# Post-norm transformer layer on eight cores: quantizing the attention output in the projection loop instead of in a pass of its own

### What does this kernel compute?

```python
# per batch element: T=2048, D=1024, 16 heads, I=2816
scores = einsum('bqhd,bkhd->bhqk', q, k) * scale * exp(-alpha * |i - j|)
y  = softmax(scores) @ v @ Wo.T + bo
x1 = layernorm(x + y)

def fp4_quant_dequant(x):                     # blocks of 16 along the last dim
    xb = x.reshape(..., n // 16, 16)
    scale = maximum(max(abs(xb)) / 6.0, 1e-12)
    xn = xb / scale
    return GRID[searchsorted(MID, abs(xn))] * sign(xn) * scale

xq = fp4_quant_dequant(x1)
h  = silu(xq @ q(w_gate).T) * (xq @ q(w_up).T)
out = layernorm(x1 + q(h) @ q(w_down).T)
```

### Which lines change?

The normalized tile is quantized right behind its normalization, in the tail of the projection loop, and stored as bf16 to a new scratch tensor through GpSimd's queue, with two staging buffers. The float32 store stays. The next stage loads bf16 and only transposes. One quantization now covers one tile (1024 columns, two halves of 512) instead of two tiles (2048 columns, two halves of 1024).

```diff
@@ -77,6 +77,7 @@
     x1_dram = nc.dram_tensor("x1_scr", [T, D], F32, kind="Internal").ap()
     wdq_dram = nc.dram_tensor("wdq_scr", [D, I_FF], BF16, kind="Internal").ap()
     wgq_dram = nc.dram_tensor("wgq_scr", [I_FF, D], BF16, kind="Internal").ap()
+    x1q_dram = nc.dram_tensor("x1q_scr", [T, D], BF16, kind="Internal").ap()
     hqT_dram = nc.dram_tensor("hqT_scr", [NTT, 128, I_FF], BF16, kind="Internal").ap()
 
     dbg = {}
@@ -101,6 +102,7 @@
         tD = [Sem(nc, es, "tDa"), Sem(nc, es, "tDb")]
         dXR = [Sem(nc, es, "dXRa"), Sem(nc, es, "dXRb"), Sem(nc, es, "dXRc")]
         dXS = [Sem(nc, es, "dXSa"), Sem(nc, es, "dXSb"), Sem(nc, es, "dXSc")]
+        dXQ = [Sem(nc, es, "dXQa"), Sem(nc, es, "dXQb")]
         dOS = [Sem(nc, es, "dOSa"), Sem(nc, es, "dOSb")]
         dWQ = [Sem(nc, es, "dWQa"), Sem(nc, es, "dWQb")]
         dHS = [Sem(nc, es, "dHSa"), Sem(nc, es, "dHSb")]
@@ -593,6 +595,21 @@
                 add_vals = {}
                 store_vals = {}
                 sq_vals = {}
+                xq_vals = {}
+                p3_es = ExitStack()
+                p3_sb = lambda n, sh, dt: p3_es.enter_context(nc.sbuf_tensor(n, sh, dt))
+                p3xn = p3_sb("p3xn", [128, 1024], F32)
+                p3c1 = p3_sb("p3c1", [128, 1024], BF16)
+                p3c2 = p3_sb("p3c2", [128, 1024], BF16)
+                p3cc = p3_sb("p3cc", [128, 1024], BF16)
+                p3m = p3_sb("p3m", [128, 1024], I8)
+                p3r = p3_sb("p3r", [128, 64], F32)
+                p3s = p3_sb("p3s", [128, 64], F32)
+                x1qo = p3_sb("x1qo", [128, 2 * 1024], BF16)
+                qd = {"r": p3r.ap(), "s": p3s.ap(), "xn": p3xn.ap(),
+                      "c1": p3c1.ap(), "c2": p3c2.ap(), "cc": p3cc.ap(),
+                      "m": p3m.ap()}
+                x1q_rt = x1q_dram.rearrange("(t p) d -> p t d", p=128)
 
                 def p3_head(tt):
                     s3 = tt % 3
@@ -667,12 +684,25 @@
                     p.do("scalar", lambda e, tt=tt, s3=s3: e.dma_start(
                         out=x1_rt[:, tt, :], in_=raa[:, s3, :]), dXS[s3], 16)
                     store_vals[tt] = dXS[s3].n
+                    g2 = tt % 2
+                    p.wait("vector", sA, sA.n)
+                    if tt >= 2:
+                        p.wait("vector", dXQ[g2], xq_vals[tt - 2])
+                    for st in quant_stages(raa[:, s3, :], D, qd,
+                                           x1qo.ap()[:, g2 * 1024:(g2 + 1) * 1024]):
+                        st()
+                    p.wait("gpsimd", sV, sV.n)
+                    p.do("gpsimd", lambda e, tt=tt, g2=g2: e.dma_start(
+                        out=x1q_rt[:, tt, :],
+                        in_=x1qo.ap()[:, g2 * 1024:(g2 + 1) * 1024]), dXQ[g2], 16)
+                    xq_vals[tt] = dXQ[g2].n
 
                 p3_head(0)
                 for tt in range(1, NTT):
                     p3_head(tt)
                     p3_tail(tt - 1)
                 p3_tail(NTT - 1)
+                p3_es.close()
                 if debug:
                     for s_ in dXS:
                         p.wait("gpsimd", s_)
@@ -694,13 +724,14 @@
             x1qTa = x1qT.ap().rearrange("p (c t) -> p c t", t=T)
             x1_rt = x1_dram.rearrange("(t p) d -> p t d", p=128)
 
-            with nc.sbuf_tensor("x1sl", [128, 2 * 2 * D], F32) as x1sl, \
-                 nc.sbuf_tensor("x1q", [128, 2 * 2 * D], BF16) as x1q:
-                x1sla = x1sl.ap().rearrange("p (q t d) -> p q t d", q=2, d=D)
-                x1qa = x1q.ap().rearrange("p (q t d) -> p q t d", q=2, d=D)
+            with nc.sbuf_tensor("x1qb", [128, 2 * 2 * D], BF16) as x1qb:
+                x1qa = x1qb.ap().rearrange("p (q t d) -> p q t d", q=2, d=D)
+                x1q_rt4 = x1q_dram.rearrange("(t p) d -> p t d", p=128)
                 for s_ in dXS:
                     p.wait("sync", s_)
                     p.wait("scalar", s_)
+                for s_ in dXQ:
+                    p.wait("sync", s_)
                 ps_tp4 = nc.psum_tensor("ps_tp4", [128, 2048], BF16)
                 ps_tp4t = ps_tp4.__enter__()
                 x1q_reads = [0, 0]
@@ -710,19 +741,15 @@
                     p.wait("sync", sT, x1q_reads[par])
                     p.wait("sync", dS, dS.n)
                     p.do("sync", lambda e, sl=sl, par=par: e.dma_start(
-                        out=x1sla[:, par, :, :],
-                        in_=x1_rt[:, 2 * sl:2 * sl + 2, :]), dS, 16)
-                    p.wait("vector", dS, dS.n)
-                    p.wait("vector", sT, x1q_reads[par])
-                    emit_quant(x1sl.ap()[:, par * 2 * D:(par + 1) * 2 * D], 2 * D, qb,
-                               x1q.ap()[:, par * 2 * D:(par + 1) * 2 * D])
-                    p.wait("tensor", sV, sV.n)
+                        out=x1qa[:, par, :, :],
+                        in_=x1q_rt4[:, 2 * sl:2 * sl + 2, :]), dS, 16)
+                    p.wait("tensor", dS, dS.n)
                     x1q_reads[par], x1qT_done = emit_pe_tp(
                         [(x1qTa[:, j, 2 * sl * 128:(2 * sl + 2) * 128],
                           [x1qa[:, par, t2, j * 128:(j + 1) * 128] for t2 in range(2)])
                          for j in range(NCT)], ps_tp4t)
                     if debug:
-                        p.wait("gpsimd", sV, sV.n)
+                        p.wait("gpsimd", dS, dS.n)
                         p.do("gpsimd", lambda e, sl=sl, par=par: e.dma_start(
                             out=dbg["d_x1q"].rearrange("(t p) d -> p t d", p=128)[:, 2 * sl:2 * sl + 2, :],
                             in_=x1qa[:, par, :, :]), dG, 16)
```

### What does the profiler show before the change?

The page is one execution under the profiler, slowest core; times in us unless marked ns, Lnnn a source line. Parts: engine busy times, 40 slices in busy tenths (PEclk is TensorE's granted clock), DMA queues, the critical chain, the costliest instruction groups (busy, mean ns, idle before and its releaser), DMA issues.

```text
span 3236.7 us, 26072 instructions; the slowest of 8 cores (3218.6 to 3236.7 us)
## 1 busy us (share of the span) xinstructions
PE 1552.0 (48%) x7186; PEld 544.2 (17%) x7186; DVE 2218.9 (69%) x3256; ACT 980.6 (30%) x892; POOL 31.3 (1%) x53
## 2 busy tenths in 40 slices
PE   5776454545455555555630010000046666663398
PEld 2332111111111111111210000000022222221243
DVE  2005877788777787776368878888868888888233
ACT  1223444444444444444331111111112222222022
POOL 0000000000000000000000000000000000000000
PEclk9887667666665766666865555555568888887599
DMA  5110000000000000000531011111100111111344
GB/s 78 26 26 23 23 19 23 18 23 19 23 18 23 16 20 17 14 20 4 149 124 39 26 65 39 39 39 39 39 1 22 39 39 45 39 39 39 122 172 156
DMA packets 91551, 141.19 MB, mean 44 GB/s; under 512 B 59666, under 2 KB 59666, under 8 KB 91410
## 3 DMA queue, kind: packets, MB, share of 16 engines
q1 hardware_dynamic: 76290, 90.76, 9.1%
q0 software_dynamic: 10512, 31.99, 4.1%
q10 hardware_dynamic: 4608, 16.78, 1.3%
HBM read 104.35 MB, written 36.18 MB: 43 GB/s over the span
## 4 chain that ended last, share of the span: by engine, by line
DVE 49%; PE 20%; issue 13%; ACT 9%; DMA 6%; DVEq 1%; SPq 1%; ACTq 0%; POOL 0%; POOLq 0%
DVE SDr L524 13%; ACT PT L536 5%; PE ps_o L922 5%; DVE qc L188 4%; DVE qxn L158 4%; DVE qr L151 4%; PE ps_q L328 4%; PE ps_av L472 2%; DVE qc L178 2%; DVE qc L185 2%; DVE qm L183 2%; DVE qc L160 2%; PE ps_tp L216 2%; PE ps_q L348 2%; DVE qm L173 2%
## 5 line engine op out<-in xcount | busy, mean ns | idle before, releaser
L524 DVE TENSOR_TENSOR SDr<-ps_s,Wd 128x512 f32<-128x512 f32 x1024 | 631.5, 682 | 281.0 <-PE ps_s L498 222.0
L536 ACT ACTIVATE PT<-SDr 128x2048 bf16<-128x2048 f32 x256 | 475.1, 1903 | 442.5 <-DVE SDr L524 423.2
L498 PE MATMUL ps_s<-QT,KT 64*128 64x512 bf16 x1024 | 263.4, 505 | 431.6 <-DVE SDr L524 429.5
L164 ACT ACTIVATE qcc<-qc 128x1024 bf16<-128x1024 bf16 (+1 forms) x84 | 99.1, 1180 | 881.8 <-DVE qc L160 881.8
L472 PE MATMUL ps_av<-PT,VV 128*64 128x512 bf16 x1024 | 273.6, 526 | 183.4 <-DVE QT L562 183.4
L816 PE MATMUL ps_g<-wgT,x1qT 128*128 128x512 bf16 (+1 forms) x768 | 215.2, 434 | 179.5 <-DVE hbuf L835 178.9
L216 PE MATMUL ps_tp<-idn,wqo 128*128 128x128 bf16 x352 | 51.8, 291 | 458.7 <-DVE wqo L189 431.1
L479 PE MATMUL ps_d<-PT,ones 128*64 128x512 bf16 x1024 | 269.0, 516 | 0.0
L498 PEld LDWEIGHTS ps_s<-QT,KT 64*128 64x128 bf16 x1024 | 59.3, 97 | 759.8 <-issue 759.7
L822 PE MATMUL ps_u<-wuT,x1qT 128*128 128x512 bf16 (+1 forms) x768 | 185.2, 388 | 0.0
L922 PE MATMUL ps_o<-wdT,hin 128*128 128x512 bf16 x704 | 154.8, 384 | 1.8 <-DMA x1in<-x_scr 1.8
(11 more groups left out here) (110 smaller groups left out, 2100.1 us busy)
## 6 DMA issues: line engine op xcount, KB each, us to landing
awst<-wd SPq DMA_DIRECT2D x16, 704.0 KB
wst<-wu SPq DMA_DIRECT2D x11, 1024.0 KB
hqT_scr<-hqT POOLq DMA_DIRECT2D x16, 704.0 KB, 3.4
hin<-hqT_scr SPq DMA_DIRECT2D x16, 704.0 KB
xres<-x SPq DMA_DIRECT2D x16, 512.0 KB, 4.3
x_scr<-ra ACTq DMA_DIRECT2D x16, 512.0 KB, 2.7
x1sl<-x_scr SPq DMA_DIRECT2D x8, 1024.0 KB
x1in<-x_scr SPq DMA_DIRECT2D x16, 512.0 KB
```

The source lines that it names most:

```text
L498: e.matmul(out=ps.ap()[:, b2 * 512:b2 * 512 + QC], lhsT=KTa[rq0:rq0 + 64, hp, kt * 128:(kt + 1) * 128], rhs=QTa[rq0:rq0 + 64, hp, qc * QC: ...
L524: return e.tensor_tensor(out=SDr.ap()[:, s8 * 512:(s8 + 1) * 512], in0=ps.ap()[:, b2 * 512:b2 * 512 + QC], in1=wd_ap, op=ALU.mult)
L536: e.activation(out=PT.ap()[:, 4 * g * QC:(4 * g + 4) * QC], in_=SDr.ap()[:, r8 * 2048:(r8 + 1) * 2048], func=AF.Exp), sA, 1)
```

### How long did it take before?

| | |
|---|---|
| time, median of 2 runs | 3247.63 us (3235.14 to 3260.13) |
| the profiled execution | 3238.23 us |
| its span on the slowest core | 3236.7 us (cores 3218.6 to 3236.7) |
| granted TensorE clock, mean by core | 0.697 to 0.706 |
| TensorE matmul busy | 1552.0 us, 48% |
| VectorE busy | 2218.9 us, 69% |
| ScalarE busy | 980.6 us, 30% |
| chain that ended last, shares | VectorE 49%, TensorE 20%, issue 13%, ScalarE 9%, DMA 6% |

### What did the forecast say?

VectorE was taken to bound both joined stages. First add at 1571 us plus 336 us of loop gave 1906; store, load and transposes gave 1945 against about 1885, so +60 us: 3308 us, range 3286 to 3330.

### Did it help?

New time over old: 1.0185, so slower.

The kernel after takes 3304.07 us (median of 11 runs, 3299.75 to 3340.03) against 3247.97 us for the kernel before (10 runs): ratio 1.0185, with a 95% interval of 1.0137 to 1.0234. It is slower by some 1.9%, and the interval is clear of 1. The profiled execution spans 3298.2 us on its slowest core (3288.8 to 3298.2), where before it was 3236.7 us.

The account below looks back on a forecast made before the run.

Parts of the forecast that it names:

- VectorE as the limit of both stages: Projection and following stage: VectorE bounds both, busy 50.0 of 97 us in the first, 27.1 us a slice in the second.
- The split at 3.2 us a tile, 51 us in all: Quantization in halves of 512 columns: 14.8 us a tile instead of 11.6, costing 3.2 us a tile, 51 us in all.
- The stop for ScalarE at 2.5 us a tile: Joined loop: VectorE waits for ScalarE's normalized tile, 3.5 us from square to normalization, one filled, 2.5 idle.
- A tile of the loop at 21.0 us: Joined projection loop: 2.5 (add, reduce) + 3.6 (ScalarE) + 14.8 (quantization) = 21 us a tile.
- the forecast 1906: End of the joined loop: from the first add at 1571 us, 2.5 + 15 x 21.0 + 18 = 336 us.
- The unoverlapped store and reload at 7 us, and transposes at 4 us a slice: After the loop: last store and first bf16 load about 7 us, eight slices of transposes 4 us each, end at 1945.
- +60 us: Both joined stages: end at 1945 us against about 1885 before, so 60 us slower.
- The way in which it would have ended not slower: Small quantization at the large one's cost, in VectorE's idle time: 286 us from 1571, 28 us less, 3220 us.
- TensorE's clock, for which the prediction counted nothing: Projection matmuls: under 8 us a tile at half clock, hidden behind 21 us of VectorE; clock already at 1.2 GHz level when quantizing.
- which side of 2%: Whole program: sum just under 2% above before; chances 0.50 within 2%, 0.46 slower by over 2%, 0.04 faster by over 2%.

Follow-up runs that it names:

- The kernel with both edits: The kernel after, with each tile quantized in one piece of 1024 columns and issued one tile later: 3228.62 us, ratio to before 0.9907.

### Why was the prediction right?

The main cause of the slower time: in the joined loop VectorE sets the pace, and the change gives it more to do and a new reason to stop. Quantizing a tile of 1024 columns in two halves of 512, where two tiles had been done in two halves of 1024, makes twice as many operations of half the size. With that alone, in the old place, the two stages took 49.4 us longer (363.8 instead of 314.4 us, program 3303.6 us). And in the new place VectorE waits for ScalarE's normalization of the tile, 43.8 us in 16 tiles; with each quantization issued one tile later that wait was gone and the stages took 40.1 us less than in the changed kernel. The 49.4 us and the wait of 43.8 us are 93.2 us in sum, and the trace shows 61.1 us more, so the move itself saves about 32 us. That this saving is real is shown by the kernel with one piece a tile and the later issue: there the stages took 23.2 us less than before the change, and 8.9 us of new waits for a first square were still in it. By the traces it is for the most part VectorE's old waits, 23.3 us for stores of earlier tiles and 11.9 us for the first reload, less 4.1 us more before the copies of the transposes.

Point by point:

- VectorE as the limit of both stages. Right for the quantization before and for the whole changed loop, in which TensorE waits 14 to 16 us for VectorE's add before each of the last twelve tiles. Wrong for the projection stage before: there VectorE was busy for 50.0 of 97 us, and its adds waited for the stores of earlier tiles. The sum did not suffer, since it counts the new loop from its first add and sets it against the old end as traced. From the last copy into `x1qT` on, both kernels take the same 1352 us, so nothing behind the two stages changed.
- The split at 3.2 us a tile, 51 us in all, worked out from the 512-column operations of the attention stage. Right: 14.80 us a tile instead of 11.6, 50.9 us in eight slices. Of each pair of operations that replaces one, the busy time grows by 0.16 us (2 x 692 - 1225 ns for the multiply, 2 x 427 - 694 for the additions of constants), and 0.1 us more goes into the gap before the extra operation. Twelve such pairs a tile, times 0.26 us, are the 3.1 to 3.2 us. The Trainium skill, page "VectorE: DVE Perf Modes", section on the TRN2 errata, gives a float32 add of two tensors as (N + 151) / 0.96 ns for N columns. By that formula 512 columns take 691 ns and, as an estimate, 1024 take 1224 ns; the 692 and 1225 ns that this trace shows for a float32 multiply agree.
- The stop for ScalarE at 2.5 us a tile. Right in kind, 0.2 us short: the trace has 2.74 us, which over 16 tiles is 4 us.
- A tile of the loop at 21.0 us. Right: nine of the fourteen full turns take 20.9 to 21.0 us, four 21.3, one 21.2. The last quantization ended at 1910.1 us instead of the forecast 1906, as TensorE let VectorE wait 1.5 us for the second tile, and some turns were up to 0.35 us longer than forecast.
- The unoverlapped store and reload at 7 us, and transposes at 4 us a slice. Right: 6.6 and 3.8 us, with all eight slices 2 us less than forecast, which takes back half of what the loop was late. The end of the two stages was put at 1945 us and came at 1946.8, and +60 us stands against +61.1 us by the trace.
- The way in which it would have ended not slower: the cost of the large pieces, run in VectorE's idle time, for a stage 28 us shorter than before. The kernel with both edits is near to that case: 23.2 us shorter than before, program 3228.6 us, ratio 0.9907 (0.9859 to 0.9956). The missing 5 us are more than covered by the 8.9 us for which VectorE waits for the first square when there is no second half to work on.
- TensorE's clock, for which the prediction counted nothing. In the first 97 us the granted clock was 0.64 instead of 0.89, with TensorE busy for 39.4 us of them instead of 70.5, and the sixteen main matmuls of each of the last twelve tiles took 4.9 to 6.5 us, where before most took 3.6. As forecast this cost nothing, since they lie under 21 us of VectorE's work. The kernel with both edits, with the turns at 15.6 us, still has VectorE wait for them only three times, 28.5 us in sum, 26.6 of them before the first add.

The median, 3304 us, is 4 us below the forecast of 3308. That is less than the runs of one kernel differ, and so close a hit is in part luck: the medians lie 56 us apart and the two traced spans 61.5. On which side of 2% the change falls is not settled either, since the interval of the ratio reaches from 1.0137 to 1.0234; the forecast had put this as nearly even, 0.50 against 0.46.

### What carries over to other kernels?

Where an engine is the limit of a stage, price a fused form by the count and the size of its operations, not by the elements: here the same quantization cost 11.6 us a tile in pieces of 1024 columns and 14.8 us in pieces of 512, and that difference times 16, 51 us, was larger than the 32 us that the saved reload and the filled gaps gave. The Trainium skill, page "Perfetto Trace Analysis", section "Optimizing Scalar/DVE Operations", says that grouping into larger operations can improve throughput when the engine is saturated, and the kernel with one piece a tile (43.6 us less) agrees. And work that is moved right behind its producer inherits the producer's latency at each turn; issued one tile later, with a buffer that was there anyway, it cost none (40.1 us less).

### What did the runs show that was not expected?

- The two costs add: taking off the split and the wait one by one gave 43.6 and 40.1 us, both together 84.3 us. That is 0.6 us from the sum, less than the cores of one trace differ.
- Some turns of the changed loop are about 0.35 us longer than the others. In each of them a single VectorE operation begins about 0.35 us later than it does in the other turns, and it is another operation each time: a mask comparison at 1652.80 us, an addition of constants at 1692.70 us. The first five of these delays come 38 to 40 us apart. What causes them stays open; over the stage they make about 2 us.
- A VectorE operation that does not wait for the one before it starts without the 0.1 us gap: the add at 1659.27 us begins 0.08 us before the last multiply of the quantization (1658.66 + 0.69) has ended, and so it is in every turn from the third add on. The gap of the quantization's operations goes with the wait of each for its predecessor; no run took such a wait out, so that this is not shown to be its cause.
